# A top-4 graph layer in Trainium: first adjacency tile over two DMA queues, more dummy matmuls, projection in parts, tile 3 ahead of the short tile

## What was changed

Tile 0's left part is issued first on SyncE's queue, and its right part on ScalarE's queue; `x`'s transpose follows, and tile 1. The dummies go from 32 to 48, and the 8 and 4 dummies further on are gone. The projection runs behind tile 0's transposes, in three parts (tiles 0 to 3, 4 to 7, 8 to 10). Its copy out of PSUM goes from ScalarE to VectorE. Tile 3 is loaded and prepared before the 74-row tile; VectorE makes the high parts of tiles 2, 4, 6 and 8 (before: 2, 5, 8). TensorE takes `k` in the order 2, 3, 4, 5, 10, 6, ... (before 2, 3, 10, 4, ...), and transposes the last blocks of tiles 0 and 1 behind `k` = 2 instead of ahead of it; VectorE copies both out behind the 74-row tile's low part.

```diff
-    ORDER = [0, 1, 2, T - 1] + list(range(3, T - 1))
+    ORDER = [0, 1, 2, 3, T - 1] + list(range(4, T - 1))
-    HI_BY_VECTOR = [2, 5, 8]
+    HI_BY_VECTOR = [2, 4, 6, 8]
-    WARM_UP = 4
-    WARM_ON = 8
+    WARM_UP = 12
+    Y_CUTS = (4, 8)
...
         def _(sp):
+            sp.dma_start(A[:, 0, 0:HALF], adj[0:P, 0:HALF]).then_inc(left_landed[0], 16)
             sp.dma_start(xt_sb, x_t[:, :]).then_inc(small_landed, 16)
-            for t in range(NT):
-                sp.dma_start(A[:, t, 0:HALF], adj[t * P:(t + 1) * P, 0:HALF]).then_inc(left_landed[t], 16)
-                sp.dma_start(A[:, t, HALF:N], adj[t * P:(t + 1) * P, HALF:N]).then_inc(adj_landed[t], 16)
+            sp.dma_start(A[:, 1, 0:HALF], adj[P:2 * P, 0:HALF]).then_inc(left_landed[1], 16)
+            sp.dma_start(A[:, 1, HALF:N], adj[P:2 * P, HALF:N]).then_inc(adj_landed[1], 16)
...
+            act.dma_start(A[:, 0, HALF:N], adj[0:P, HALF:N]).then_inc(adj_landed[0], 16)
             act.dma_start(wt_sb, w_t[:, :]).then_inc(small_landed, 16)
...
             copy_first(1)
-            act.wait_ge(y_ready, T)
-            nc.scalar.activation(y_sb[:, 0:(T - 1) * C], y_acc[:, 0:(T - 1) * C], ACT.Copy).then_inc(y_copied, 1)
-            nc.scalar.activation(y_sb[0:LAST, (T - 1) * C:T * C], y_acc[0:LAST, (T - 1) * C:T * C],
-                                 ACT.Copy).then_inc(y_copied, 1)
             row_sum(2)
...
             lo_part(1)
+            dve.wait_ge(y_ready, T)
+            nc.vector.tensor_copy(y_sb[:, 0:(T - 1) * C], y_acc[:, 0:(T - 1) * C]).then_inc(y_copied, 1)
+            nc.vector.tensor_copy(y_sb[0:LAST, (T - 1) * C:T * C], y_acc[0:LAST, (T - 1) * C:T * C]).then_inc(y_copied, 1)
             fill(3)
             reciprocal_sum(2)
             own_hi(2)
             lo_part(2)
+            reciprocal_sum(3)
             for n in range(3, T):
                 t = ORDER[n]
-                if n == 3:
-                    reciprocal_sum(t)
                 if t in HI_BY_VECTOR:
                     own_hi(t)
                 if n < T - 1:
                     reciprocal_sum(ORDER[n + 1])
                 lo_part(t)
-                if n < 5:
-                    fill(n + 1)
+                if n == 4:
+                    fill(4)
+                    fill(5)
...
             with pe.Fori(0, WARM_UP):
-                for _ in range(8):
+                for _ in range(4):
                     idle_matmul()
...
-            pe.wait_ge(small_landed, 32)
-            project(range(T))
             pe.wait_ge(hi_left, 1)
             transpose_blocks(0)
-            for _ in range(WARM_ON):
-                idle_matmul()
+            pe.wait_ge(small_landed, 32)
+            project(range(Y_CUTS[0]))
             pe.wait_ge(first_fill, 1)
             product(0, 0, P, 0, 0)
             pe.wait_ge(lo_ready, at[0])
             product(0, 0, P, 0, 1)
             transpose_blocks(1)
-            for _ in range(WARM_ON // 2):
-                idle_matmul()
+            project(range(Y_CUTS[0], Y_CUTS[1]))
             pe.wait_ge(hi_left, 2)
             transpose_blocks(2)
+            project(range(Y_CUTS[1], T))
             product(0, 0, P, 1, 0)
...
-            pe.wait_ge(mixed_ready, at[1])
-            transpose_blocks(4)
-            transpose_blocks(5)
-            for k in (2, 3, T - 1, *range(4, T - 1)):
+            for k in (2, 3, 4, 5, T - 1, *range(6, T - 1)):
...
                 last1 = products(1, 1, P, k)
+                if k == 2:
+                    pe.wait_ge(mixed_ready, at[1])
+                    transpose_blocks(4)
+                    transpose_blocks(5)
```

## The program it belongs to

```python
def _laplacian(A):
    d = jnp.sum(A, axis=-1)
    dinv = 1.0 / jnp.sqrt(d)
    return A * dinv[:, None] * dinv[None, :]

def _poly(A, theta):
    t = jax.nn.sigmoid(theta)
    P = jnp.eye(A.shape[-1], dtype=A.dtype)
    seg = P
    for i in range(theta.shape[0]):      # theta has 2 entries
        seg = seg @ A
        P = P + seg * t[i]
    return P

S = _laplacian(_poly(_laplacian(adj), theta))
rank = jnp.argsort(jnp.argsort(-S, axis=-1), axis=-1)
S = S * jnp.where(rank < 4, 1.0, 0.0)
out = _layernorm(x + (S @ x) @ W.T + b, axis=-1)
```

## The kernel as it stood

| | us |
|---|---|
| time, median of 3 runs | 225.73 |
| lowest, highest | 225.01, 226.48 |
| the profiled execution's own time | 226.64 |
| its span | 224.8 |
| TensorE matmul busy | 214.3 (95%) |
| VectorE busy | 161.7 (72%) |
| ScalarE busy | 52.6 (23%) |
| TensorE busy, 0 to 10 us of the span | 8.21 |
| TensorE busy, 25 to 30 us of the span | 3.45 |
| TensorE busy, 30 to 200 us of the span | all of it |

### One profiled run, no edit

How to read it: one execution, slowest core, us unless ns; L and a number is a source line. 1 busy time by engine, 2 the same in 40 slices (tenths; PEclk the granted TensorE clock), 3 DMA queues, 4 the chain that set the end, 5 groups by cost and what they waited for, 6 DMA issues and landing times.

```text
span 224.8 us, 3679 instructions
## 1 busy us (share of the span) xinstructions
PE 214.3 (95%) x1402; PEld 120.4 (54%) x1402; DVE 161.7 (72%) x288; ACT 52.6 (23%) x71; POOL 77.9 (35%) x87
## 2 busy tenths in 40 slices
PE   6999799999999999999999999999999999999943
PEld 6955355554555555555555555555578755546633
DVE  0666798309990799819999999999249177099893
ACT  2369997704000100002020020020020261000000
POOL 4323699301000000002674664754601504506430
PEclk9999999999999999999999999999999999999995
DMA  5999399969702940060101100110100100100110
GB/s 161 355 377 417 102 190 173 170 157 214 139 3 97 225 82 0 1 186 0 21 20 20 19 19 12 25 23 12 29 3 4 28 0 13 11 0 20 21 25 6
DMA packets 34281, 19.00 MB, mean 85 GB/s; under 512 B 31471, under 2 KB 31479, under 8 KB 34267
## 3 DMA queue, kind: packets, MB, share of 16 engines
q1 hardware_dynamic: 31278, 17.06, 30.1%
q0 software_dynamic: 1536, 1.40, 3.3%
q10 hardware_dynamic: 1452, 0.36, 0.7%
HBM read 11.67 MB, written 0.71 MB: 55 GB/s over the span
## 4 chain that ended last, share of the span: by engine, by line
PE 80%; DVE 11%; ACT 4%; DMA 2%; issue 1%; DVEq 0%
PE acc L746 70%; PE acc L825 6%; PE acc L760 2%; DMA prod<-wt_dram 2%; DVE prod L598 2%; DVE RL L482 1%; ACT RH L336 1%; ACT RH L328 1%; DVE row_b L618 1%; DVE prod L668 1%; ACT RT L351 1%; PE acc L868 1%; PE tp L734 1%; DVE prod L592 1%; DVE idx L605 1%
## 5 line engine op out<-in xcount | busy, mean ns | idle before, releaser
L746 PE MATMUL acc<-RH,RT 128*128 128x512 f16 (+3 forms) x651 | 144.1, 349 | 1.8 <-DVE RL L482 1.6
L746 PEld LDWEIGHTS acc<-RH,RT 128*128 (+1 forms) x651 | 62.8, 98 | 60.5 <-issue 2.8
L319 POOL DMA_INDIRECT row_b<-y_scratch,idx x44 | 51.9, 1180 | 108.1 <-DVE idx L605 95.3
L746 PE MATMUL acc<-RL,RT 128*128 128x512 f16 (+4 forms) x341 | 85.8, 348 | 0.0
L746 PEld LDWEIGHTS acc<-RL,RT 128*128 (+3 forms) x341 | 33.2, 97 | 30.8 <-issue 0.5
L396 ACT ACTIVATE prod<-acc,t1s 128x1354 f32<-128x1354 f32 x8 | 11.1, 1388 | 57.1 <-PE acc L746 44.7
L582 DVE SCALAR_TENSOR_TENSOR prod<-A,c,prod 128x1354 f32<-128x1354 f32 (+1 forms) x9 | 14.5, 1609 | 13.1 <-ACT prod L396 6.8
L542 DVE SCALAR_TENSOR_TENSOR row_b<-A,row_a 128x1354 bf16<-128x1354 f32 (+1 forms) x11 | 16.5, 1567 | 7.9 <-DMA row_a<-col_scratch 7.9
L598 DVE TENSOR_TENSOR prod<-prod,row_a 128x1354 f32<-128x1354 f32 (+5 forms) x14 | 17.7, 1267 | 5.5 <-DMA row_a<-col_scratch 5.0
L482 DVE SCALAR_TENSOR_TENSOR RL<-A,rdS,RH 128x1354 f16<-128x1354 f32 (+1 forms) x11 | 18.3, 1661 | 4.7 <-ACT RH L336 4.2
L542 DVE SCALAR_TENSOR_TENSOR row_a<-A,row_b 128x1354 bf16<-128x1354 f32 (+1 forms) x11 | 16.5, 1563 | 7.0 <-DMA row_b<-col_scratch 7.0
(11 more groups left out here) (107 smaller groups left out, 108.5 us busy)
## 6 DMA issues: line engine op xcount, KB each, us to landing
A<-adj_dram SPq DMA_DIRECT2D x8, 677.0 KB, 11.8
row_a<-col_scratch SPq DMA_DIRECT2D x2, 677.0 KB, 4.4
A<-adj_dram SPq DMA_DIRECT2D x2, 357.0 KB, 5.0
row_b<-y_scratch,idx POOLq DMA_INDIRECT x44, 2.5
row_b<-col_scratch SPq DMA_DIRECT2D x1, 677.0 KB, 4.6
A<-adj_dram SPq DMA_DIRECT2D x2, 320.0 KB, 4.8
prod<-xt_dram SPq DMA_DIRECT2D x1, 338.5 KB, 2.1
A<-adj_dram SPq DMA_DIRECT2D x1, 338.5 KB
```

What stands on the lines that cost most here:

```text
L319: pool.indirect_dma_start(z[0:m, q % 2, k, :], None, y_dram[:, :], bass.IndirectOffsetOnAxis(ap=idx[0:m, q % 2, k:k + 1], axis=0)).then_in ...
L746: last = nc.tensor.matmul(acc[0:m, place, to:to + z_ - a], RT[0:rows_k, block_k, bass.ds(i * P, m)], moving[0:rows_k, k, a:z_], start=k == ...
```

## Timing with the edit

Faster: a run takes 1.0% less time than it did.

The changed kernel takes 223.88 us, the median of 10 runs (222.80 to 224.79); the kernel before, beside it, 226.26 (225.01 to 226.73). The ratio is 0.9895, with a 95% interval of 0.9875 to 0.9914: about 2.4 us faster. Medians of the experiments leave out an execution that is over 1.5% above the fastest of its kernel, which takes one of four from the run with the old transfers (232.61 us; with it the median is 228.76) and one of four from the run with 32 dummies (230.81 us).

The account below looks back on a forecast made before the run. The end moves with when TensorE has its low parts and runs gap-free. k = 4 at 28.8 stands for k = 3 at 25.4, 2.0 us below 27.43: 225.7 - 2.0 = 223.7 us, range 222.4 to 225.2.

Parts of the forecast that it names:

- The direction: Whole kernel: faster; by over 1% chance 0.42, within 1% 0.52, slower by over 1% 0.06.
- the bound: From 27.43 us to the last tile TensorE never stops; the end moves with when it has the low parts needed.
- the kind of sum: Start of k = 3 moves from 27.43 to 25.4, 2.0 us less; the rest keeps its pace: 225.7 - 2.0 = 223.7.
- The transfer: Front, tile 0's right half: with 338 KB fewer ahead of it, VectorE starts 0.9 us earlier than 6.95.
- The clock: Front: dummies fill the time to about 7, so transposes at about 8.0 are ready to run near the full level.
- The strongest way to the other side: Idle time between dummies and transposes holds TensorE at the lower clock level until about 25 us; time 227 us.
- The chain to k = 4: VectorE's chain: tile 2's low part 18.6, the 74-row tile's 24.9, k = 4 at 28.8; TensorE idles 2.0 us there.

## Looking back

### Why the prediction was right, and which terms were mis-sized

The forecast was 223.7 us, and the time is 223.88. The direction, the bound and the kind of sum hold; several parts of the sum do not.

**The bound holds.** The forecast had the end move with the moment at which TensorE gets the low part that it stops for. TensorE works without a gap from that stop to the last tile, and VectorE's wait for the last tile's product is 6.8 us before and 6.7 after. The stop was at k = 3, at 27.43 us, and is now at k = 4, at 27.68, which stands for k = 3 at 24.23, as one k takes 3.45 us. So in the profiled executions it comes 3.2 us earlier, and the last tile's product 3.05 us.

**Main cause.** Tile 0 is usable 2.35 us earlier (VectorE starts on its right part at 4.60 instead of 6.95 us), and TensorE's work from the transposes on runs at the higher of the clock's two levels, which it had reached at 4.8 us and kept. It takes both. With the transfers put back, the changed kernel took 228.59 us; TensorE then idled 2.89 us ahead of the transposes and the granted clock was 0.50 from 8 to 14 us; with that idle time filled by more dummies (76) it took 226.76, and with the new transfers as well 223.88. With the new transfers, but 32 dummies instead of 48, it took 226.39, no better than the kernel before at 226.38. So within the changed kernel the transfers are worth 2.9 us with the clock kept up, and the 16 dummies 2.5 to 2.8 us with the transfers in place. In the kernel before, 48 dummies instead of 32 and nothing else gave 225.15 against 226.35. The new transfers alone in the kernel before were not run.

**Why both: the chain that ended last.** It begins like this in the kernel before (start, time, what):

```profile
0.74 4.58 DMA prod<-wt_dram
5.36 4.78 PE acc L760 x22
10.14 0.98 PE tp L734 x8
```

and like this in the changed kernel:

```profile
1.19 6.10 DMA prod<-wt_dram
7.33 1.10 PE acc L760 x8
```

Tile 0's transfer stands in neither. Before, the projection at the lower level kept TensorE until after the tile was there, so an earlier tile alone had little to give on that path. With 48 dummies in the kernel before, the same 22 instructions took 2.62 us, and the chain began with tile 0's transfer. That is what the forecast did not see: it took the 4.78 us of projection as a cost of its place, and they were in part a cost of the clock. In the changed kernel the next thing in the way is the projection's weights, for which TensorE waits 0.28 us at 7.33 us.

**The transfer was mis-sized.** The forecast had VectorE 0.9 us earlier, from the 338 KB of x's transpose that no longer go ahead of the tile. It was 2.35 us. The forecast counted the bytes ahead of the tile and not the issuing. Before, SyncE's queue issued x's transpose (0.60 us) and the left part ahead of the right part:

```profile
0.73 0.60 SPq L218 DMA_DIRECT2D prod<-xt_dram  x1
...
1.39 0.81 SPq L220 DMA_DIRECT2D A<-adj_dram  x1
...
2.25 0.42 SPq L221 DMA_DIRECT2D A<-adj_dram  x1
```

After, ScalarE's queue issues the right part at once:

```profile
0.74 0.41 ACTq L354 DMA_DIRECT2D A<-adj_dram  x1
```

The issue is 1.51 us earlier (2.25 to 0.74), and the way from issue to VectorE's start is 0.84 us shorter (4.70 to 3.86): the second figure is near the 0.9 us of the forecast, the first is what it lacked. This split is read from the rows; no run moved one transfer at a time. The Trainium skill, in "DMA: Bandwidth & Descriptors", section "Issuing engines are not separate DMA queues", says that starting transfers from several engines saves only the time of issuing them, which it calls usually small beside the transfer. These rows agree that issuing time is saved; here the 1.51 us saved compare with 3.86 us from issue to use, and are more than the 0.84 us by which that way became shorter.

**The clock came out better than the forecast's own times allowed.** It had the dummies to about 7 and the transposes at about 8.0 us, "near the full clock level". They ran to 6.43, and the transposes came at 6.55 in 0.68 us. The strongest way to the other side, a lower level kept by idle time, was no remote case: in one execution of the changed kernel with 32 dummies idle times of 1.73 and 1.07 us were followed by it, and in the kernel before with the new order 1.48 us was, behind which the transposes took 1.03 us. Had the tile come when the forecast had it, 48 dummies would have left about 1.6 us idle (8.0 less 6.43, an estimate), so that the clock stayed up was in part luck: the tile's error shielded the clock's. The forecast gave the way to the other side 227 us; a case of it, the changed kernel with the old transfers, took 228.59.

**The chain to k = 4.** The forecast had tile 2's low part at 18.6, the 74-row tile's at 24.9, k = 4 at 28.8 and 2.0 us idle there. The trace has 18.2, 24.1, 27.68 and 1.38. Tile 1's high part, forecast for 11.9, was there at 10.8. Against the forecast, tile 2's part is only 0.4 us earlier, as TensorE's own work paces the front there: VectorE's second copy of transposed blocks waited 0.95 us for it. ScalarE had the 74-row tile's high part ready at 22.4, not 23.2. These small terms add up to 1.1 us at k = 4.

**Why the sum was right all the same.** Partly by luck. By the trace the stop is 3.2 us earlier, and the forecast had 2.0; the medians differ by 2.4. The forecast took its 2.0 from 225.7, the median of three runs, and the kernel before has 226.26 over ten: a base 0.5 us too low and a gain 0.4 us too small nearly cancel. The trace shows more than the medians because the execution profiled before was 0.4 us above its median and the one after 0.9 us below. Single executions scatter by 1.7 us before and 2.0 us after, and the scatter goes with TensorE's mean granted clock. In the changed kernel the four executions at 0.989 or more took 222.80 to 223.54 us and the six below that 223.70 to 224.79. Of 26 executions of the kernel before, the seven at 0.978 or 0.979 took 225.13 to 226.13 and the other 19, at 0.973 to 0.975 or 0.985 to 0.987, 226.00 to 226.88. No run changed this, so whether the clock is the cause stays open, and so does what sets it in an execution.

**The new order brings nothing.** Tile 3 ahead of the 74-row tile puts TensorE's stop one k later and costs what it gives. The changed kernel with the old order took 223.13 us (ratio 0.987, 0.9835 to 0.9906; the whole change has 0.9895, which lies inside), and the kernel before with the new order alone 226.11 (ratio 1.0001). The forecast counted k = 4 at 28.8 as k = 3 at 25.4 and so priced this rightly, but did not say that this part brings nothing.

**The projection behind the transposes** was not run by itself. With the old transfers and the clock up, the version with the projection ahead of the transposes took 225.15 us and the one with it behind them 226.76. These two differ in the order, in the engine of the projection's copy and in the number of dummies too, so the 1.6 us are not the move's alone; the order showed no effect. The comparison gives no sign that the move gains anything where x is there before the tile. In the kernel before, the projection's copy on ScalarE (0.59 us) also lay on the chain that ended last; putting it on VectorE was not run by itself either, and how much of the gain beyond the 48 dummies is due to it stays open. In the changed kernel the weights land at 7.3 us, behind the start of the transposes, and the projection cannot go ahead of them without holding them up.

### What to carry to other kernels

Where TensorE must wait for the first data, size the dummies by the moment at which the data lands, and look at them again whenever a transfer is moved: 16 dummies were worth 2.5 to 2.8 us here in the changed kernel and 1.2 us in the one before. Take a part of a change back alone on the chip before it is kept for its idea, as the new order here gives nothing. For the first transfer on the path, count the time at which its queue issues it as well as the bytes ahead of it.

### What the runs showed of the hardware

- An idle time of TensorE as short as 1.48 us (7.6 to 9.1 us, in the kernel before with the new order) was enough to bring the lower level: the granted clock fell at 8.3 us and rose again at 15.2. With the old transfers it fell at 7.8 us, within 2.89 us of idle time, and rose at 14.6; with 32 dummies, in the execution of 230.81 us, it fell at 7.8, within 1.07 us of idle time behind 1.73 us and eight transposes, and rose at 21.5. Yet the idle time of 1.4 to 1.65 us at k = 3 or k = 4, behind many microseconds of full work, never lowered it: three products take 0.73 or 0.74 us behind it in every trace here. The length of one idle time alone does not settle it; what does is not shown.
- The higher level came at 4.4 to 6.9 us in seven of the eight traces, and in the kernel before at 13.9 us, though TensorE had idled only 0.20 and 0.26 us between its first dummy and then. So the low front of that trace is not the price of an idle time; why it rose so late no run shows. Where 48 dummies run ahead of the old front, it came at 6.9 us, later than the moment at which 32 dummies end (5.2).
- The table of the clock gives 1.00 from 4 to 14 us of the kernel before, and so reads as full, while the instructions say otherwise: 22 projection instructions in 4.78 us, where the same 22 took 2.62 us with 48 dummies. The trace's first stretch of recorded clock begins only at 13.9 us; the time ahead of it has no record, and the view shows that as 1.00. The time of a known instruction is the better witness. The Trainium skill, in "TensorE: Matmul & The Clock Gate", section "What you observe", has 128x128x128 bf16 matmuls at about 107 ns each at the start of work and 56 ns later on. The 32 dummies of the kernel before took 3.57 us, 112 ns each, which agrees with the first figure.
- So the same front does not run at the same level each time: with 32 dummies and the projection behind them, the projection took 4.78 us in one trace and 2.58 us in another, at nearly the same time of the kernel (226.64 and 225.90 us).
